# A graph-attention and expert kernel: edge placement, logit-weight products, the order of the first loads, and how expert rows reach the output

**Trace summary.** The page is one execution under the profiler, slowest core; times in us unless marked ns, Lnnn a source line. Parts: engine busy times, 40 slices in busy tenths (PEclk is TensorE's granted clock), DMA queues, the critical chain, the costliest instruction groups (busy, mean ns, idle before and its releaser), DMA issues.

```text
span 1489.8 us, 20048 instructions
## 1 busy us (share of the span) xinstructions
PE 1307.8 (88%) x7017; PEld 1097.1 (74%) x7017; DVE 1098.4 (74%) x2456; ACT 506.9 (34%) x799; POOL 82.7 (6%) x90
## 2 busy tenths in 40 slices
PE   2799999999899979999999999999999967999900
PEld 1455666666455549999988999989999967999900
DVE  5699899999689799999998889865344464544323
ACT  6200233333111115454545554562111114554400
POOL 2300000000000000000000000000000002111041
PEclk9999999999999999999999999999999978999955
DMA  5300004021032431223231824124333327666255
GB/s 149 108 1 0 16 22 170 26 78 49 13 109 88 147 97 42 65 76 121 74 122 42 306 70 141 67 85 113 94 94 86 91 87 200 223 201 208 78 160 181
DMA packets 100008, 152.77 MB, mean 103 GB/s; under 512 B 36804, under 2 KB 66836, under 8 KB 99920
## 3 DMA queue, kind: packets, MB, share of 16 engines
q1 hardware_dynamic: 71548, 113.75, 24.8%
q10 hardware_dynamic: 18420, 20.74, 4.4%
q0 software_dynamic: 9952, 17.11, 4.1%
HBM read 111.35 MB, written 40.18 MB: 102 GB/s over the span
## 4 chain that ended last, share of the span: by engine, by line
PE 45%; DVE 19%; DMA 4%; issue 4%; POOL 2%; ACT 1%; POOLq 0%; DVEq 0%; ACTq 0%
PE PS L656 16%; PE PS L731 13%; DVE junk L1189 9%; DVE pr L1232 4%; PE PS L765 3%; PE PS L767 3%; PE PS L766 3%; DVE tt L1224 3%; POOL gg L503 2%; DMA gg<-expert_rows,rowI 1%; DMA asB<-logit_rows 1%; PE PS L759 1%; PE PS L642 1%; DMA expert_rows<-ye 1%; PE PS L603 1%
## 5 line engine op out<-in xcount | busy, mean ns | idle before, releaser
L656 PE MATMUL PS<-hs,pr 125*125 125x193 f32 x2400 | 406.6, 330 | 21.4 <-DVE pr L1232 15.3
L656 PEld LDWEIGHTS PS<-hs,pr 125*125 125x125 f32 x2400 | 394.2, 189 | 31.1 <-issue 16.1
L563 PE MATMUL PS<-W,x1T 128*125 128x384 f32 x720 | 257.1, 485 | 1.1 <-ACT hsbuf L843 0.6
L886 ACT ACTIVATE ex<-tt,as 125x1250 f32<-125x1250 f32 x120 | 158.0, 1344 | 117.7 <-DVE tt L1224 117.7
L1232 DVE SCALAR_TENSOR_TENSOR pr<-ex,CT 125x1250 f32<-125x1250 f32 x120 | 174.4, 1454 | 15.7 <-ACT ex L886 11.9
L1224 DVE SCALAR_TENSOR_TENSOR tt<-uB,as,vB 125x1250 f32<-125x1250 f32 x120 | 181.3, 1512 | 0.0
L563 PEld LDWEIGHTS PS<-W,x1T 128*125 128x125 f32 x720 | 133.2, 187 | 64.2 <-ACT hsbuf L843 1.2
L1189 DVE CUSTOM_DVE_ANT_0 junk<-asB,NEG 125x1250 bf16<-125x1250 f32 x120 | 168.3, 1453 | 12.6 <-DMA asB<-logit_rows 12.4
L580 PE MATMUL PS<-oh_dst,oh_src 128*125 128x417 f16 x600 | 131.9, 341 | 13.2 <-DVE oh_dst L1138 13.2
L580 PEld LDWEIGHTS PS<-oh_dst,oh_src 128*125 128x125 f16 x600 | 80.8, 136 | 77.5 <-issue 25.1
L539 PE MATMUL PS<-xnT,W 128*128 128x417 f32 (+1 forms) x216 | 95.9, 532 | 15.1 <-DMA W<-in_L_gnn_W_ah_dram 15.1
(11 more groups left out here) (196 smaller groups left out, 1761.3 us busy)
## 6 DMA issues: line engine op xcount, KB each, us to landing
W1s<-in_L_ffn_W_dram SPq DMA_DIRECT2D x8, 1536.0 KB, 8.5
h_rows<-hsbuf ACTq DMA_DIRECT2D x60, 187.5 KB
hs<-h_rows SPq DMA_DIRECT2D x12, 937.5 KB
emb_t<-embT SPq DMA_DIRECT2D x6, 1875.0 KB, 13.4
EBs<-emb_t SPq DMA_DIRECT2D x60, 187.5 KB, 3.9
expert_rows<-ye ACTq DMA_DIRECT2D x24, 375.0 KB
asB<-logit_rows SPq DMA_DIRECT2D x12, 625.0 KB, 5.1
uB<-uv_rows SPq DMA_DIRECT2D x12, 625.0 KB
```

The source lines that it names most:

```text
L563: mm = pe.matmul(PS[0:T, 6 + i % 2, 0:HALF], x1T[:, k, t * T:(t + 1) * T], W[b][:, k, c * HALF:(c + 1) * HALF], start=(k == 0), stop=(k == ...
L656: mm = pe.matmul(PS[0:T, b, r * 256:r * 256 + CP], pr[u % DEPTH][:, dt * T:(dt + 1) * T], hs[head % 2][:, st, :], start=(st == 0 and r == ...
L886: act.activation(ex[u % DEPTH][:, :], tt[u % DEPTH][:, :], ACT.Exp, bias=as2[:, u:u + 1]).then_inc(s_ex, 1)
```

**Timings so far.**

| what | us |
|---|---|
| time, median of 3 | 1488.19 |
| span of the profiled execution | 1489.8 |
| TensorE busy (share of span) | 1307.8 (88%) |
| VectorE busy | 1098.4 (74%) |
| ScalarE busy | 506.9 (34%) |
| x1 product, 216 matmul instructions | 95.9 |
| placement matmuls, 320 of 200 columns | 46.4 |
| adds of the counts into CT, 50 instructions | 40.5 |
| copy-out of a half of h, 60 instructions on ScalarE | 29.5 |
| one-hot tiles of the count stage, 200 oh_dst and 200 oh_src | 108.4 and 50.7 |
| h matmuls (720) and count matmuls (600) | 257.1 and 131.9 |
| multiply-and-sum of logit weights, 96 and 48 instructions of 192 columns | 27.4 and 13.7 |
| gather of expert rows, 20 indirect DMAs, median to landing | 8.6 |
| W_ah, 2304 KB, issue to landing | 24.6 |
| W_out, 6912 KB, issue to landing | 31.2 |

**Reference program.**

```
xn = layernorm(x);  x1 = relu(xn @ W_ah + b_ah)
for each of 3 layers:                       # gat_conv
    h = (x1 @ W).reshape(N, 4, 192)
    as_n = (h * a_src).sum(-1);  ad_n = (h * a_dst).sum(-1)
    e = leaky_relu(as_n[src] + ad_n[dst], 0.2)
    p = exp(e - segment_max(e, dst)[dst]);  alpha = p / segment_sum(p, dst)[dst]
    out = relu(segment_sum(alpha * h[src], dst) + b)
x2 = x + relu(concat(outs) @ W_out + b_out)
y = layernorm(x2);  top-2 experts of y @ Wg, softmax weights w
ye = (y[buf] @ W1a * silu(y[buf] @ W1b)) @ W2      # per expert, capacity 187 per choice
result = x2 + sum over the two choices of w * ye   # dropped rows add nothing
```

**Modification.** Six parts, over the whole program:

- Start: x is loaded by GpSimd's queue (four tiles right after the edges, six later), W_ah by SyncE's queue once the second tile of x is there, and the layer biases later. The statistics of the odd tiles are made by VectorE (bn_stats) and those of the even ones by ScalarE. CT is cleared by VectorE as 32-bit words instead of by GpSimd. Four tiles are transposed before the x1 product and six between its units.
- Placement: one 128-column one-hot instruction without a factor and one of 200 32-bit words, whose factor is a word of two 16-bit ends, replace two 128-column ones with factors and one of 200 16-bit elements. One matmul of 400 columns replaces two of 200.
- Logit weights: VectorE makes one product of 768 columns after each of the first 36 groups, and ScalarE sums it in four instructions of 192 with an accumulator, between count_store of that group and what follows. Two product buffers.
- The group loop of VectorE, a counted loop of two iterations per four groups before, is written out.
- Experts: row tiles of 128, 128 and 120 instead of three of 125, and no pad column (376 columns in both). Gate weights go through DRAM and are gathered by expert slot; ScalarE applies them as it copies ye out of PSUM.
- End: x2 is stored to a DRAM table when it is made, each expert's three row tiles are added to it by indirect DMA with an add, and at the end the table is copied to the output by two DMAs, DRAM to DRAM. The 20 gathers, the 20 VectorE combinations and the 10 stores are gone.

The core of the diff:

```diff
 RT = 3
-ROWS = RT * T
-assert TOPK * CAP < ROWS and NG * SLOTS >= E + NT * (SLOTS - 1) - SLOTS
...
+    w_dram = nc.dram_tensor("token_weights", (TOPK * (N + 1), 1), F32, kind="Internal").ap()
+    acc_dram = nc.dram_tensor("result_rows", (N + ROWS, D), F32, kind="Internal").ap()
...
+        def result_half(engine, q):
+            rows = slice(q * N // 2, (q + 1) * N // 2)
+            a, b = (t_[rows, :].rearrange("n d -> (n d)").rearrange("(r c) -> r c", c=N * D // 2 // RESULT_RUNS)
+                    for t_ in (out, acc_dram))
+            engine.dma_start(a, b).then_inc(s_od[q], 16)
...
-            for t in range(NT):
-                sp.dma_start(X[:, t, :], x[t * T:(t + 1) * T, :]).then_inc(s_x[t], 16)
+            sp.wait_ge(s_x[1], 16)
             sp.dma_start(W[0][:, :, :], W_ah.rearrange("(k p) n -> p k n", p=P)).then_inc(s_wah, 16)
             sp.dma_start(b_ahT[:, :], b_ah.rearrange("(k p) -> p k", p=P)).then_inc(s_small, 16)
-            for l in range(LAYERS):
-                sp.dma_start(blT[:, l * KT:(l + 1) * KT],
...
-                sp.dma_start(out[t * T:(t + 1) * T, :], gg[t][:, 1, :]).then_inc(s_od[t % 3], 16)
-            for q in range(3):
-                sp.wait_ge(s_od[q], 16 * len(range(q, NT, 3)))
+            for q in range(RT):
+                sp.wait_ge(s_add[q], 16 * EXPERTS)
+            result_half(sp, 0)
+            sp.wait_ge(s_od[0], 16)
...
+            for t in range(X_EARLY):
+                g.dma_start(X[:, t, :], x[t * T:(t + 1) * T, :]).then_inc(s_x[t], 16)
...
-            for t in range(NT):
-                for k in range(TOPK):
-                    g.indirect_dma_start(out=gg[t][:, k, :], out_offset=None, in_=ye_dram[:, :],
-                                         in_offset=bass.IndirectOffsetOnAxis(
-                                             ap=rowI[:, TOPK * t + k:TOPK * t + k + 1], axis=0)).then_inc(s_g[t], 16)
+            def gather_weights(u):
+                n = RSIZE[u % RT]
+                g.indirect_dma_start(out=wslot[0:n, u:u + 1], out_offset=None, in_=w_dram[:, :],
+                                     in_offset=bass.IndirectOffsetOnAxis(ap=weightI[0:n, u:u + 1], axis=0)
+                                     ).then_inc(s_wsl, 16)
+            def add_rows(u):
+                e, j = divmod(u, RT)
+                n = RSIZE[j]
+                g.wait_ge(s_yee, 2 * u + 2)
+                if j == 0:
+                    for q in range(RT):
+                        if e >= 1:
+                            g.wait_ge(s_add[q], 16 * e)
+                g.indirect_dma_start(out=acc_dram[:, :],
+                                     out_offset=bass.IndirectOffsetOnAxis(ap=resultI[0:n, u:u + 1], axis=0),
+                                     in_=ye[j][0:n, :], in_offset=None, compute_op=ALU.add).then_inc(s_add[j], 16)
+            for j in range(RT):
+                gather_rows(j)
+            for e in range(EXPERTS):
+                if e + 1 < EXPERTS:
+                    for j in range(RT):
+                        gather_rows(RT * (e + 1) + j)
+                if e == 0:
+                    g.wait_ge(s_idx, 1)
+                    g.wait_ge(s_tw, 16)
...
-                                mp = pe.matmul(PS[:, 4 + i, 0:ST], pick[n % RING][:, i, :], put[n % RING][:, :],
-                                               start=(n == 0), stop=(n == ET - 1))
-                            mp.then_inc(s_perm, 1)
+                            pe.matmul(PS[:, 4, 0:2 * ST], pick[n % RING][:, :], put_ends[n % RING],
+                                      start=(n == 0), stop=(n == ET - 1)).then_inc(s_perm, 1)
             def h_half(i, ks=range(KT)):
...
+            def logit_weights(n):
+                l, k, sd = n // (2 * KT), n // 2 % KT, n % 2
+                act.wait_ge(s_wp, n + 1)
+                if n >= 1:
+                    act.wait_ge(s_wu, n)
+                for h in range(HEADS):
+                    col = l * 2 * HEADS + sd * HEADS + h
+                    ins = act.activation(wjunk[:, h, :], wprod[:, n % 2, h * C:(h + 1) * C], ACT.Copy,
+                                         accum_out=wa[:, k, col:col + 1])
+                ins.then_inc(s_wu, 1)
+                if n % (2 * KT) == 2 * KT - 1:
+                    act.wait_ge(s_wu, n + 1)
+                    act.sem_inc(s_wa, 1)
             def h_store(i):
...
-                count_store(2 * i)
-                h_store(H_FIRST + i)
-                count_store(2 * i + 1)
+                for g in (2 * i, 2 * i + 1):
+                    count_store(g)
+                    if g < 2 * LAYERS * KT:
+                        logit_weights(g)
+                    if g == 2 * i:
+                        h_store(H_FIRST + i)
...
                     for c in range(2):
                         act.wait_ge(s_yb, 2 * u + c + 1)
...
+                        act.activation(ye[j][0:n, c * HALF:(c + 1) * HALF], PS[0:n, 6 + c, 0:HALF],
+                                       ACT.Copy, scale=wslot[0:n, u:u + 1]).then_inc(s_yee, 1)
                         if e + 1 < EXPERTS and 2 * j + c < 2 * RT - 2:
                             rows_high(2 * RT * (e + 1) + 2 * j + c + 2)
-                    act.wait_ge(s_yee, 2 * u + 2)
...
+                v.wait_ge(s_x[t], 16)
+                for c in range(2):
+                    ins = v.bn_stats(st1[:, t // 2, 6 * c:6 * c + 6], X[:, t, c * HALF:(c + 1) * HALF])
+                link(ins)
+                link(v.bn_aggr(mv1[:, t // 2, :], st1[:, t // 2, :]))
+                v.tensor_scalar(ve[:, t:t + 1], mv1[:, t // 2, 1:2], LN_EPS, None, ALU.add).then_inc(s_var, 1)
+            v.memset(CT_words[:, :], 0.0).then_inc(s_ctz, 1)
             link(v.memset(one_row[:, :], 1.0))
+            statistics(1)
...
-                    v.tensor_scalar(pick[q][:, i, :], iota1[0:T, 0:P], slot1[:, ds(t, 1)], end[:, ds(t, 1)],
-                                    ALU.is_equal, ALU.mult)
-                v.tensor_scalar(put[q][:, :], iota1[0:T, 0:ST], tile1[:, ds(t, 1)], None,
-                                ALU.is_equal).then_inc(s_pick, 1)
+                v.tensor_scalar(pick[q][:, :], iota1[0:T, 0:P], slot1[:, ds(t, 1)], None, ALU.is_equal)
+                v.tensor_scalar(put[q][:, :], iota1[0:T, 0:ST], tile1[:, ds(t, 1)], ends_word[:, ds(t, 1)],
+                                ALU.is_equal, ALU.mult).then_inc(s_pick, 1)
...
-                                           1.0, 0.0, ALU.mult, ALU.add, wa[:, k, col:col + 1]).then_inc(s_wj, 1)
-                    wcols[0] += 1
-                    if wcols[0] >= 2:
-                        v.wait_ge(s_wj, wcols[0] - 1)
-                if k == KT - 1 and sd == 1:
-                    v.wait_ge(s_wj, wcols[0])
-                    v.sem_inc(s_wa, 1)
+                if n >= 2:
+                    v.wait_ge(s_wu, n - 1)
+                Wk = Wt if l == 2 else W[(l + 1) % 2]
+                v.tensor_tensor(wprod[:, n % 2, :], Wk[:, k, :], aB[:, sd, :], ALU.mult).then_inc(s_wp, 1)
             def onehots(par, n):
...
-                    onehots(1, i * 2 + 1)
-                    add_counts(0, i * 2)
-                    onehots(0, i * 2 + 2)
-                    add_counts(1, i * 2 + 1)
-                while len(pending) > 2 * LAYERS * KT * (NG // 4 - 1 - seg) // (NG // 4):
-                    logit_weights(*pending.pop(0))
+            for n in range(NG - 2):
+                onehots((n + 1) % 2, n + 1)
+                add_counts(n % 2, n)
+                if n < 2 * LAYERS * KT:
```

More of the change, by code:

```diff
@@ L67 @@
 RT = 3
-ROWS = RT * T
-assert TOPK * CAP < ROWS and NG * SLOTS >= E + NT * (SLOTS - 1) - SLOTS
+ROWS = 376
+RSIZE = [P, P, ROWS - 2 * P]
+assert TOPK * CAP <= ROWS and NG * SLOTS >= E + NT * (SLOTS - 1) - SLOTS
 def gnn_moe(nc, x, src, dst, W_ah, b_ah, Wl, a_src, a_dst, bl, W_out, b_out, Wg, W1, W2, out):
@@ L230, in gnn_moe @@
         ohs, oht = tensors["ohs"], tensors["oht"]
-        y, yT, W1h, W1l, sg, ye = (
-            [tensors[f"{k}{i}"] for i in range(2)] for k in ("y", "yT", "W1h", "W1l", "sg", "ye"))
+        y, yT, W1h, W1l, sg = (
+            [tensors[f"{k}{i}"] for i in range(2)] for k in ("y", "yT", "W1h", "W1l", "sg"))
+        ye = [tensors[f"ye{i}"] for i in range(3)]
         W1s, W2s, W2h, W2l, XgTh, XgTl, acth, actl = (
@@ L254, in gnn_moe @@
         s_wt = sem("w2_for_logits_loaded")
+        s_bl = sem("layer_biases_loaded")
+        s_var = sem("variance_ready")
         s_hd = sems("h_written", 4)
-        s_xg, s_od = (sems(n, 3) for n in ("rows_gathered", "result_written"))
-        s_g = sems("expert_rows_gathered", NT)
+        s_xg = sems("rows_gathered", 3)
+        s_od = sems("result_written", 2)
         s_c, s_ctz, s_ssq, s_rstd, s_xn, s_tp, s_tpe, s_x1, s_x1e = (sem(n) for n in (
@@ L302, in gnn_moe @@
         ROUTED = NT - 2
-        X_LAG = 4
-        PERM_FROM, PERM = 2, 10
+        RESULT_RUNS = 160
+        X_EARLY = 4
+        X_AFTER_PLACE = {1: 7, 5: 8, 11: 9}
+        X_LATE_FROM = 2
```

(121 more changed lines are left out.)

183 lines of the change are left out of this document (104 added, 79 removed).

**Estimate beforehand.** The prediction took TensorE alone to bound the start and a loop between engines to bound 36 count-stage groups. Its terms: 1488 - 22 (start) + 51 (count) - 39 (end) - 4 (experts) = 1474 us, range 1450 to 1498.

**After the run.** Change in run time: -1.7%.

The changed kernel takes 1461.6 us (median of 4, 1459.17 to 1468.98) against 1487.62 us: the ratio is 0.9831, with a 95% interval of 0.9803 to 0.986. The profiled execution has a span of 1457.4 us, against 1489.8 us before.

A forecast was written before the change was run, and what follows sets the result against it.

The forecast's parts named there:

- Start: Up to the end of the places: earlier W_ah load and two-instruction places leave TensorE alone setting the end, 22 us less.
- Count stage: Groups adding counts: a loop between engines costs 5.5 us in each of 36 groups, 270 us in all, 51 us more.
- The wait for the next layers: Count stage: a layer's a rows and W load only after the previous layer's last sum, costing some 15 us.
- Attention and the projection between them stay: Between the count stage and the experts: attention and the projection were to keep their time, no term in the sum.
- End: After the last expert product: weighted copy, indirect add and table copy take some 37 us instead of 76, 39 us less.
- The danger that it named: Experts or end: slow DRAM adds give back only 10 us, about 1503 us; chance 0.20 of slower by over 0.3%.
- Experts: Expert stage: fewer waits for a free ye, 4 us less.

**Why the prediction was right, and where its steps missed.**

The kernel became 26.0 us faster (1487.62 to 1461.6 us); 1474 us was forecast, within 1450 to 1498 us.

The main cause of the measured gain is the new end: adding each expert's rows to a table in DRAM while later experts are computed, and copying the table out once, leaves 21.6 us after the last copy-out of expert rows, where storing them, gathering them back by token and combining them took 68.7 us. The kernel before with only the new expert and end parts took 1463.27 us, as fast as the full change within the intervals. The new start (22.9 us gained up to the first add of counts) was taken back by the new way of making the logit weights (25.4 us lost between the first and the last add).

Step by step, by the two profiled executions:

- **Start, forecast -22 us, measured -22.9 us.** Forecast was that an earlier load of W_ah and places of two instructions in place of three leave TensorE alone to set the end. The x1 product began at 27.9 us (29 forecast), the last placement matmul came at 133.6 us (141 forecast) in place of 159.5 us, and the chain of waits there runs through TensorE, as forecast. With the old three-instruction places put back the first add came at 165.6 us. So the new start without them gives 4.9 us, and the two-instruction places on top of it the other 18.0 us, because VectorE was the full engine with the old ones (25.00 of 25 us, from 75 to 100 us) and TensorE is with the new ones. The new put writes 32-bit words and takes longer, 377 ns in place of 258 ns (a mean over all 160), and pays all the same, since one of two picks is gone and the other takes 249 ns in place of 301 ns. By the Trainium skill, "VectorE: DVE Perf Modes", section "The perf-mode tier table (the rule you actually need)", a one-source tensor_scalar in SBUF runs at four elements a cycle in 16 bits and at two in 32 bits; the longer put points the same way, but it also has a factor that the old one lacked, and no run changed the width alone.
- **Count stage, forecast +51 us, measured +25.4 us: the mechanism held, two terms were too large.** The circle of add of counts, product, four sums on ScalarE and copy-out of the next counts was there, in 36 groups, but at 4.88 us a group and not 5.5 us. The four sums were put at 2.0 us; they took 1.5 us (164.40 to 165.90 us), as an accumulator read of 0.19 us runs beside the next sum and the sums start 0.35 us apart. The wait for the next layers was put at 15 us and was 9.2 + 2.3 = 11.5 us. 36 x 0.62 us and 3.5 us make 25.8 us, which is the miss. That the circle is the cause was shown: with the same instructions but each sum made one group later, the adds stood 4.07 us apart and the kernel took 1446.3 us; with the logit weights made on VectorE as before, and the rest of the change kept, it took 1439.45 us.
- **"Attention and the projection between them stay": this step failed.** Attention stayed (978.8 and 979.1 us at its end), but the projection's chunks took 214.3 us in place of 201.1 us. Nine stores of 375 KB of x2 had been put into SyncE's queue, each in front of the next load of a chunk. ScalarE's wait for chunks rose from 55.8 to 74.6 us. TensorE stood idle 11.5 us of the stretch (214.3 - 202.83) in place of 3.2 us (201.1 - 197.92), and its busy time for the same matmuls rose by 4.9 us. Two other kernels with the same stores in the same place, one with the old start and count stage and one with the old places, took 222.0 and 224.9 us there, at a granted clock of 0.94 and 0.93. With the nine stores asked for by GpSimd instead the stretch took 202.4 us at a granted clock of 1.00 and the kernel 1448.54 us. The prediction left this term at nothing: the diff had the line in it, and the prediction did not ask which queue it stood in.
- **End, forecast -39 us, measured -47.1 us.** The last indirect add was finished 6.7 us after its issue began (5.1 us after the issue ended), not after about 11 us, and the copy from DRAM to DRAM took 14.1 us, not 21 us. The forecast's own sum was loose too: these two terms and a weighted copy of about half a microsecond make some 33 us, where it used 37. And it read 76 us from the last expert product to the old end. By the trace the last product ended at 1418.3 us, 71.5 us before the end, and 22.2 us before it in the changed kernel. The danger that it named, adds that land slowly and hold the expert stage, did not come: waits for an add within that stage were 1.2 us in all.
- **Experts, forecast -4 us, measured +1.4 us.** From the first gather of rows to the last copy-out the stage took 196.8 us in place of 195.4 us. ScalarE's waits of 25.6 us for the store of old expert rows went, but waits of 15.8 us for the gathered gate weights came, and the 48 copy-outs with a factor per row take 582 ns each in place of 491 ns. These do not add up to the 1.4 us, and no run separated them.

The misses are -25.6 us (count), -8.1 us (end), -0.9 us (start), -2.2 us (absorbed ahead of attention), +13.0 us (projection) and +5.4 us (experts); they sum to -18.4 us, which leads from the -14 us forecast to the -32.4 us between the two profiled executions. So the total was nearer than its terms by luck: 36.8 us of misses one way were half offset by 18.4 us the other way, 13.0 us of them from a step that the prediction left out. The medians lie 26.0 us apart, as the profiled execution of the changed kernel was its fastest of four and the others took up to 1468.98 us.

**What to carry to other kernels.**

- Handing a reduction to an idle engine is free only if that engine is never made to wait inside an order on which the giver itself waits. Count the circle, not the busy time; here one group of delay between product and sum took 15 us off, with the same instructions.
- A new DMA costs what stands behind it in its queue. Ask for every added store which load follows it and how soon that load is needed: the same nine stores cost 12 us in front of chunk loads (214.3 against 202.4 us for that stretch), 22 us in front of an expert's weights (220.1 against 198.1 us), and about 1 us in the projection on GpSimd's queue, with none of these loads behind them.
- A change of many parts can look like one modest gain while its parts gain 70 us and lose 38 us; points that both traces share, taken in order, show in which stretch each gain and loss lies before any run is made. Which part of the change caused it is then for a run to show.

**What the runs showed of the hardware.**

- An indirect DMA that adds 120 rows of 3 KB to rows in DRAM was finished 6.7 us after its issue began, 1.6 us of it the issue itself; the plain store of 125 expert rows at the end of the kernel before took 7.7 us from the start of its issue.
- Two DMAs that copy 3750 KB from DRAM to DRAM, half each from two queues, landed in 14.1 us.
- ScalarE's sums of 192 columns take 351 ns each and an accumulator read of 187 ns, but start every 0.35 us: the reads cost nothing in a row of sums.
- The same projection code took between 201 and 225 us. In the three kernels with no store of x2 in front of chunk loads it took 201.1 to 202.4 us at a granted clock of 0.99 or 1.00; in the five with the stores there it took 213.9 to 224.9 us at 0.98 to 0.93. Among these five ScalarE's wait for chunks does not tell the order (74.6 us with the 214.3 us, 63.0 us with the 222.0 us), and the granted clock does. Of the two levels, 1.2 and 2.4 GHz, an average of 0.93 means moments at the lower one. That it fell because TensorE had paused fits these traces, but no run changed the clock alone.
- In the count stage of the changed kernel TensorE was busy 1.76 us of the 10 us from 206 to 216 us, in the wait for the next layer's W. Its granted clock was then 0.50 from 216 to 222 us and 0.99 from 222 to 240 us.
